# Probs x v four chunks at a time, and projections spread over the chunks, in a two-layer attention kernel

### What does this kernel compute?

```python
for Wqkv, bqkv, Wp, bp in (layer0, layer1):
    xn = group_norm(x, 32)                       # x: (2, 256, 1024)
    q, k, v = split(Wqkv @ xn + bqkv)            # 8 heads of 32 channels
    p = softmax(q.T @ k / sqrt(32), axis=-1)     # (1024, 1024) for each head
    x = x + Wp @ concat_heads(v @ p.T) + bp
```

### What does the change do?

Probs x v runs after chunks 3 and 7, four chunks of probs each time, and lags one chunk instead of two (LEFT). A projection bank's matmuls are dealt out in two or three shares, each after a chunk of its own; none comes after chunk 3 or 7. Their readers (evac, split, residual), the statistics and the normalizations of the next image are placed anew. From chunks 1, 2, 3, 5, 6 and 7 the scores for the maxima come ahead of the others. The transposed maxima go into the other acc bank.

```diff
 EARLY_AT = {
-    0: ((3, 6), (4, 0), (4, 1, 0), (4, 1, 1)),
-    1: ((4, 2), (4, 2), (4, 3, 0), (4, 3, 1)),
-    2: ((4, 4), (4, 6), (4, 7, 0), (4, 7, 1)),
-    3: ((5, 0), (5, 0), (5, 1, 0), (5, 1, 1)),
-    4: ((5, 2), (5, 4), (5, 5, 0)),
-    5: ((5, 6), (5, 6), (5, 7, 0)),
-    6: ((6, 0), (6, 2), (6, 3, 0)),
-    7: ((6, 4), (6, 4), (6, 5, 0)),
-    8: ((6, 6), (7, 0), (7, 1, 0), (7, 1, 1)),
-    9: ((7, 2), (7, 4), (7, 5, 0), (7, 5, 1)),
+    0: (((4, 0), (4, 1), (4, 2)), (4, 3, 0), (4, 3, 1)),
+    1: (((4, 4), (4, 5), (4, 6)), (4, 7, 0), (4, 7, 1)),
+    2: (((5, 0), (5, 1), (5, 2)), (5, 3, 0), (5, 3, 1)),
+    3: (((5, 4), (5, 5)), (5, 5, 1), (5, 6, 0)),
+    4: (((5, 6), (6, 0)), (6, 1, 0)),
+    5: (((6, 1), (6, 2)), (6, 3, 0)),
+    6: (((6, 4), (6, 5)), (6, 6, 0)),
+    7: (((6, 6), (7, 0)), (7, 1, 0)),
+    8: (((7, 1), (7, 2)), (7, 3, 0), (7, 3, 1)),
+    9: (((7, 4), (7, 5), (7, 6)), (7, 7, 0), (7, 7, 1)),
 }
 LATE_AT = {
-    10: ((0, 0), (0, 0), (0, 1, 0), (0, 1, 1)),
-    11: ((0, 2), (0, 4), (0, 5, 0), (0, 5, 1)),
+    10: (((0, 0), (0, 1), (0, 2)), (0, 3, 0), (0, 3, 1)),
+    11: (((0, 4), (0, 5), (0, 6)), (0, 7, 0), (0, 7, 1)),
 }
 OUT_AT = {
-    0: ((1, 0), (1, 2), (1, 3, 0)),
-    1: ((1, 4), (1, 4), (1, 5, 0)),
-    2: ((1, 6), (1, 6), (1, 7, 0)),
-    3: ((2, 0), (2, 0), (2, 1, 0)),
+    0: (((1, 1), (1, 2)), (1, 3, 0)),
+    1: (((1, 4), (1, 5), (1, 6)), (1, 7, 0)),
+    2: (((2, 0), (2, 1), (2, 2)), (2, 3, 0)),
+    3: (((2, 4), (2, 5)), (2, 6, 0)),
 }
...
-STATS_AT = {0: (1, 3, 1), 1: (1, 5, 1), 2: (1, 7, 1), 3: (2, 1, 1)}
-AGGREGATE_AT, MEAN_AT, DEVIATION_AT, SECOND_AT = (2, 2, 0), (2, 3), (2, 4, 0), (2, 4, 0)
-VARIANCE_AT, VAR_AT = (2, 5), (2, 6, 0)
-ROOT_BEFORE = (2, 5)
+STATS_AT = {0: (1, 3, 1), 1: (1, 7, 1), 2: (2, 3, 1), 3: (2, 6, 1)}
+AGGREGATE_AT, MEAN_AT, DEVIATION_AT, SECOND_AT = (2, 7, 0), (3, 0), (3, 0, 1), (3, 0, 1)
+VARIANCE_AT, VAR_AT = (3, 1), (3, 1, 1)
+ROOT_BEFORE = (3, 1)
...
-NORMED_AT = [((3, 0, 0), (3, 1, 0)), ((3, 1, 1), (3, 2, 0)),
-             ((3, 3, 0), (3, 4, 0)), ((3, 5, 0), (3, 6, 0))]
-LOW_AFTER = [(3, 1), (3, 2), (3, 3), (3, 4)]
-
-
-AV_AT = {1: (-2, -1), 3: (0, 1), 5: (2, 3), 7: (4, 5)}
-LEFT = 2
+NORMED_AT = [((3, 3, 0), (3, 4, 0)), ((3, 4, 1), (3, 5, 0)),
+             ((3, 6, 0), (3, 7, 0)), ((3, 7, 1), (4, 1, 0))]
+LOW_AFTER = [(3, 4), (4, 1), (4, 2), (4, 3)]
+
+
+AV_AT = {3: (-1, 0, 1, 2), 7: (3, 4, 5, 6)}
+LEFT = 1
+SCORE_FIRST = (0, 4)
...
 def at_step(table, part, where):

-    return [k for k, steps in table.items() if steps[part] == where]
+    return [k for k, steps in table.items() if steps[part:part + 1] == (where,)]
+
+
+def shares(table, where):
+
+    return [(k, n, len(steps[0])) for k, steps in table.items() for n, at in enumerate(steps[0]) if at == where]
...
             if isinstance(i, int) and i == 0 and h == 0:
                 return misc[0:CHUNKS, 0:P]
-            return acc[h % 2][0:CHUNKS, TQ:TQ + P]
+            return acc[(h + 1) % 2][0:CHUNKS, TQ:TQ + P]
...
@@ -588,10 +593,10 @@
                                     wait(act, den_mm, n)
                             nc.scalar.activation(probs[:, c, HALF * u:HALF * u + HALF], score_bank(i, h, c, u)[:, :], ACT.Exp,
                                                  scale=SCALE).then_inc(exp_done, 1)
-                            for k in at_step(LATE_AT, 2, (h, c, u)):
+                            for k in at_step(LATE_AT, 1, (h, c, u)):
                                 evac(i, k, None, None)
                             if not last:
-                                for k in at_step(EARLY_AT, 2, (h, c, u)):
+                                for k in at_step(EARLY_AT, 1, (h, c, u)):
                                     evac(i + 1, k, layer_next, v_next)
                                 for half, steps in enumerate(NORMED_AT):
                                     for a in range(2):
...
                 if prev:
                     pe.wait_ge(*prev)
+                if not (isinstance(m, int) and m < 3):
+                    pe.wait_ge(rden_done, 2 * (m - 2))
                 nc.tensor.transpose(max_bank(i, h), neg_max[:, h % 2, :], idn[:, :]).then_inc(max_tr, 1)

             def times_values(i, h, c):
...
@@ -883,6 +890,7 @@
                 if c == 0:

                     wait(pe, head_done, n - 1)
+                    pe.wait_ge(max_evac, HEADS * ITERS if isinstance(n, int) and n == HEADS * ITERS - 1 else n + 2)
                 if h == 0 and c % 4 == 0:

                     wait(pe, v_in[c // 4], 16 * i)
...
@@ -909,51 +917,64 @@
                     if c == order[-1]:
                         mm.then_inc(den_mm, 1)

-            def products(where, w_parts, x_parts, start, stop, w_moves=False):
+            def products(where, w_parts, x_parts, first, at_end, share, w_moves=False):
+

                 pairs = [(w_parts[0], x_parts[0])] if len(w_parts) == 1 else [
                     (w_parts[a].bitcast(F32R), x_parts[b].bitcast(F32R)) for a, b in ((0, 0), (0, 1), (1, 0))]
+                mm = None
                 for n, (w_part, x_part) in enumerate(pairs):
-                    still, moving = (x_part, w_part) if w_moves else (w_part, x_part)
-                    mm = nc.tensor.matmul(where, still, moving, start=start and n == 0,
-                                          stop=stop and n == len(pairs) - 1)
+                    if n in share:
+                        still, moving = (x_part, w_part) if w_moves else (w_part, x_part)
+                        mm = nc.tensor.matmul(where, still, moving, start=first and n == 0,
+                                              stop=at_end and n == len(pairs) - 1)
                 return mm

-            def project(i, k, part, layer, prev, prologue=False):
+            def share_of(n, of, total, group, size):
+
+                return [m - size * group for m in range(total * n // of, total * (n + 1) // of)
+                        if m // size == group]
+
+            def project(i, k, n, of, layer, prev, prologue=False):

                 kind, tile, u = PROJ_ORDER[k]
                 whole = isinstance(i, int) and i == 0
-                if k < 4:
-
-                    pe.wait_ge(xn_whole if whole else xn_split,
-                               NORMED.index((part, u)) + 1 + (0 if whole else 4 * (i - 1)))
-                if k == EARLY and part == 0:
+                size = 1 if whole else 3
+                if k == EARLY and n == 0:

                     pe.wait_ge(late_in, 16 * CT * (i + 1))

-                if part == 0 and prev:
+                if n == 0 and prev:
                     pe.wait_ge(*prev)
                 where = proj_bank(k, prologue)
                 if kind == "qk":
                     col = {0: 0, 1: 2, 2: 1, 3: 3}[tile] * P
-                    if k < EARLY:
-                        w_parts = ([whole_weights(layer, part)[:, col:col + P]] if whole
-                                   else [w[:, layer, part, col:col + P] for w in (ws_hi, ws_lo)])
-                    else:
-                        w_parts = [whole_late(part)] if whole else [w[:, part, :] for w in (w_late_hi, w_late_lo)]
-                    x_parts = ([whole_norm(part, u)] if whole
-                               else [x[:, part, HALF * u:HALF * u + HALF] for x in (xn_hi, xn_lo)])
-                    mm = products(where[:, :], w_parts, x_parts, part == 0, part == 1)
+                    for t in range(CT):
+                        share = share_of(n, of, CT * size, t, size)
+                        if k < 4 and 0 in share:
+
+                            pe.wait_ge(xn_whole if whole else xn_split,
+                                       NORMED.index((t, u)) + 1 + (0 if whole else 4 * (i - 1)))
+                        if k < EARLY:
+                            w_parts = ([whole_weights(layer, t)[:, col:col + P]] if whole
+                                       else [w[:, layer, t, col:col + P] for w in (ws_hi, ws_lo)])
+                        else:
+                            w_parts = [whole_late(t)] if whole else [w[:, t, :] for w in (w_late_hi, w_late_lo)]
+                        x_parts = ([whole_norm(t, u)] if whole
+                                   else [x[:, t, HALF * u:HALF * u + HALF] for x in (xn_hi, xn_lo)])
+                        mm = products(where[:, :], w_parts, x_parts, t == 0, t == CT - 1, share)
                 else:
-                    s = P * (2 * tile + part)
-                    for t in range(CT):
-                        mm = products(where[:, C * part:C * part + C],
-                                      [whole_weights(layer, t)[:, 2 * C:3 * C]] if whole
-                                      else [w[:, layer, t, 2 * C:3 * C] for w in (ws_hi, ws_lo)],
-                                      [whole_norm(t, s // HALF)[:, s % HALF:s % HALF + P]] if whole
-                                      else [x[:, t, s:s + P] for x in (xn_hi, xn_lo)],
-                                      t == 0, t == CT - 1, w_moves=True)
```

(80 more changed lines are left out.)

### What did one profiled run look like?

How to read it: one execution, slowest core, us unless ns; L and a number is a source line. 1 busy time by engine, 2 the same in 40 slices (tenths; PEclk the granted TensorE clock), 3 DMA queues, 4 the chain that set the end, 5 groups by cost and what they waited for, 6 DMA issues and landing times.

```text
span 601.3 us, 12767 instructions
## 1 busy us (share of the span) xinstructions
PE 561.1 (93%) x4210; PEld 341.2 (57%) x4210; DVE 448.1 (75%) x774; ACT 346.5 (58%) x664; POOL 459.8 (76%) x226
## 2 busy tenths in 40 slices
PE   3979999999999999899997999899999999999995
PEld 3645544566665565466664566456666556555454
DVE  4387897777778898777786688878777788887534
ACT  2614565765566555856664555675566555666681
POOL 1603888987887878987887687889788887989891
PEclk9998988999999999999998899899999999999999
DMA  7431223123333421233331332312233532233002
GB/s 295 104 82 28 54 54 70 37 72 72 71 71 115 91 61 28 64 89 72 71 72 58 89 72 64 77 47 56 60 72 72 140 72 53 68 103 78 19 19 89
DMA packets 25236, 44.80 MB, mean 75 GB/s; under 512 B 5968, under 2 KB 16208, under 8 KB 25168
## 3 DMA queue, kind: packets, MB, share of 16 engines
q1 hardware_dynamic: 25168, 43.94, 29.2%
HBM read 4.33 MB, written 2.10 MB: 11 GB/s over the span
## 4 chain that ended last, share of the span: by engine, by line
PE 69%; DVE 16%; issue 5%; ACT 3%; POOL 2%; DMA 1%; DVEq 0%; SPq 0%; POOLq 0%; ACTq 0%
PE score_t L849 18%; PE acc L890 17%; PE score_q L866 16%; PE misc L918 10%; DVE max_part L643 8%; PE acc L907 5%; DVE rden L663 4%; POOL psums L492 2%; ACT probs L589 2%; DVE qk L723 1%; DVE xs L685 1%; DMA bs<-in_bias 1%; DVE acc L671 1%; PE score_t L918 1%; ACT ws_hi L566 1%
## 5 line engine op out<-in xcount | busy, mean ns | idle before, releaser
L643 DVE TENSOR_REDUCE max_part<-score_q 128x1 f32<-128x512 f32 x512 | 329.4, 678 | 111.5 <-PE score_q L866 109.2
L589 ACT ACTIVATE probs<-score_t 128x512 f32<-128x512 f32 x496 | 280.4, 597 | 200.5 <-PE score_t L849 185.4
L492 POOL TENSOR_TENSOR psums<-psums,probs 128x1024 f32<-128x1024 f32 x148 | 352.6, 2382 | 15.8 <-ACT probs L589 0.9
L866 PE MATMUL score_q<-k_stack,q_stack 96*128 96x512 f32 x512 | 209.2, 423 | 15.6 <-DVE max_part L643 14.9
L849 PE MATMUL score_t<-q_stack,k_stack 97*128 97x512 f32 x496 | 215.2, 436 | 7.1 <-ACT probs L589 4.2
L492 POOL TENSOR_TENSOR psums<-probs 128x1024 f32<-128x1024 f32 x32 | 76.4, 2387 | 92.7 <-ACT probs L589 92.1
L849 PEld LDWEIGHTS score_t<-q_stack,k_stack 97*128 97x128 f32 x496 | 94.3, 191 | 83.9 <-issue 37.2
L890 PE MATMUL acc<-probs,v_now 128*32 128x256 f32 x2048 | 139.9, 391 | 0.0
L866 PEld LDWEIGHTS score_q<-k_stack,q_stack 96*128 96x128 f32 x512 | 99.0, 194 | 51.6 <-DVE max_part L643 33.8
L890 PEld LDWEIGHTS acc<-probs,v_now 128*32 128x32 f32 x2048 | 54.2, 110 | 65.8 <-issue 38.0
L663 DVE RECIPROCAL rden<-acc 128x128 f32<-128x128 f32 x62 | 58.5, 947 | 11.6 <-PE acc L907 11.6
(11 more groups left out here) (116 smaller groups left out, 394.0 us busy)
## 6 DMA issues: line engine op xcount, KB each, us to landing
q_stack<-qk_hi SPq DMA_DIRECT2D x64, 128.0 KB, 2.3
k_stack<-qk_hi SPq DMA_DIRECT2D x64, 128.0 KB, 2.3
attn<-head_out SPq DMA_DIRECT2D x124, 64.0 KB, 2.0
q_stack<-qk SPq DMA_DIRECT2D x32, 128.0 KB, 2.3
k_stack<-qk SPq DMA_DIRECT2D x32, 128.0 KB, 2.4
v_now<-v_next SPq DMA_DIRECT2D x6, 512.0 KB, 2.9
xs<-in_x SPq DMA_DIRECT2D x4, 512.0 KB, 6.9
probs<-in_w SPq DMA_DIRECT2D x4, 512.0 KB, 7.2
```

The costliest lines, as they stand in the source:

```text
L492: nc.gpsimd.tensor_tensor(total, probs[:, 0, :] if a == 1 else total, probs[:, a, :], ALU.add).then_inc(sum_done, 1)
L589: nc.scalar.activation(probs[:, c, HALF * u:HALF * u + HALF], score_bank(i, h, c, u)[:, :], ACT.Exp, scale=SCALE).then_inc(exp_done, 1)
L643: nc.vector.tensor_reduce(max_part[:, h % 2, k:k + 1], score_q[(UNITS * h + k) % MAXBANKS][:, :], AX_X, ALU.max, negate=True).then_inc(max ...
L866: nc.tensor.matmul(score_q[g % MAXBANKS][:, :], q_stack[0:PARTS, slot, P * c:P * c + P], k_stack[0:PARTS, slot, HALF * u:HALF * u + HALF], ...
```

### How fast was the old version?

| | |
|---|---|
| median of 3 runs | 600.41 us (599.9 to 602.67) |
| profiled execution, its own time | 603.07 us |
| span of the profile | 601.3 us, granted TensorE clock 0.979 |
| busy: TensorE matmuls | 561.1 us (93%) |
| busy: VectorE | 448.1 us (75%) |
| busy: GpSimd | 459.8 us (76%) |
| busy: ScalarE | 346.5 us (58%) |
| chain that ended last | PE 69%, DVE 16%, issue 5%, ACT 3%, POOL 2% |

### Faster or slower?

Run time went up by 8.4%.

The kernel with the change takes 652.22 us (median, 651.36 to 652.6) and the kernel before 600.77 us (599.9 to 602.67): a ratio of 1.0842, 95% interval 1.0819 to 1.0866. The profiled execution took 651.36 us; its span is 649.6 us, and the mean granted TensorE clock fell from 0.979 to 0.940. The clock records of the traces hold two levels alone, full and half (2.4 and 1.2 GHz), so that is 2 x (1 - 0.979) x 601.3 = 25 us at the lower level before and 78 us after.

What follows compares the result with a forecast made beforehand. TensorE was taken to pace most heads, VectorE the rest. A new wait of about 1.0 us per head stood against 0.68 saved; -6 us in heads with two banks or more and +11 without projections gave net +5: 605 us, range 588 to 617.

Steps and rivals of the forecast that it cites:

- the right sign: Whole kernel: a net rise of 5 us to 605 us; chances slower 0.52, faster 0.34, within 0.5% 0.14.
- A group's entry and exit: Each probs x v group on TensorE: 0.14 us to enter, 0.20 to leave; 64 fewer at 0.34 gain TensorE 21.8 us.
- VectorE needs 5.86 us from the first score to the last maxima matmul: Chunks 4 to 7: TensorE arrives after 4.8 us, so a new wait of about 1.0 us per head, against 0.68 saved.
- Heads with two banks or more of projections: These heads about break even or gain some, with shares in all gaps and readers after chunk 3 or 7: -6 us.
- head 3 on ScalarE: Head 3's normalizations get pressed into its second half on ScalarE; no size of its own given.
- Heads with no projections: First iteration three, next two head 3, last three: lose matmuls once hidden in the wait, about 1.4 us each, +11.
- The way to the other side: Whole kernel: even spread removes today's waits on VectorE, most of 0.34 us per group is kept, about 588 us; faster 0.34.

### Why was the prediction wrong?

The prediction gave 605 us for a measured 652.2, with the right sign and a rise of 4.2 us where 51.5 was measured.

The main cause is the long groups. With the groups, their lag and the order of the scores put back and nothing else changed, the kernel took 611.5 us, so that the long groups cost 652.2 - 611.5 = 40.7 of the 51.5 us. A group of four chunks of probs x v after chunks 3 and 7 takes away the group after chunk 5, under which VectorE worked through its two reciprocals and the product. TensorE now waits for VectorE there in most heads, and it spends more time at 1.2 GHz.

Beside it stand two faults of the new tables. With GpSimd making the low halves of the norm before head 4's sums, and nothing else changed, the kernel took 628.1 us, 24.1 less; with a chunk of distance between the banks of heads 5 and 6 as well, 618.5 us, another 9.7 less. With both faults mended and short groups it took 589.3 us, so there the long groups cost 29.2 us. With both mended, long groups, the denominators moved into the group and both reciprocals under it, it took 585.9 us, 32.6 less than the 618.5 without that move; the recorded waits of the maxima matmuls for VectorE fell from 15.5 to 2.8 us and the time at 1.2 GHz from 44 to 22 us.

The costs do not add: the long groups with all the old tables took 656.2 us, more than the whole change. The early reciprocals were tried only with long groups and both faults mended. So how the other 11.5 of the 40.7 us part between VectorE's chain and what the groups do to the tables' waits is open, and so is what early reciprocals would give with short groups.

Step by step:

- A group's entry and exit cost 0.34 us, and 64 groups fewer save TensorE 21.8 us. The price held at the full clock: 32 matmuls take 1.86 us where twice 16 took 2.00, and one slow score of 0.43 us is gone. The Trainium skill (TensorEngine Tiling (Array Packing), Key Properties) says that changing the tiling mode drains TensorE; the trace is in line with that, with 0.20 us more on the first full-width score after the 32-column matmuls, though it does not show a drain as such.
- VectorE needs 5.86 us from the first score to the last maxima matmul and TensorE 4.8, so about 1.0 us of wait per head, against 0.68 saved. Right in mechanism, and in size where six projection matmuls lie in the stretch: 5.79 us on the chain with the reciprocals behind the group, 4.89 us with them under it. In heads without projections the difference is 1.6 us (5.85 and 4.24 by the matmuls' starts). What the prediction left out is that such waits came with falls of the clock.
- Heads with two banks or more of projections break even or gain, -6 us on them in all. This step failed, and it is most of the miss. The stretches from head 3 to head 7 grew by 47.3 us over three iterations; with the long groups and the old tables they grew by 17.9 us, with the new tables and short groups by 24.8. The prediction took an evenly spread share as work that can always start. It did not follow what each share waits for: the second share of the first bank waits 5.0 us, three times, for a low half of the norm, which GpSimd had behind a sum of head 4's own probs; banks 4, 5, 7 and 8 start in the chunk after the last share of the bank before and wait for its reader, 2.0 and 0.8 us. Where it named the cost of moving the normalizations (head 3 on ScalarE), it put no number on it: head 3 to 4 is still at 60.6 us with both faults mended and long groups, 51.7 with short ones, 50.3 before. The gain of 6 us came in no kernel: from head 3 to head 7 the one with both faults mended is 16.0 us over the kernel before, and with short groups too it is 3.4 us over it.
- Heads with no projections lose about 1.4 us each. Right at the full clock and low without it: four stretches of the last iteration grew from 58.4 to 67.1 us, 2.2 each. The first of them, which saw no fall of the clock, grew by 1.35 us (14.88 to 16.23); the other three hold a fall each.
- The clock stood in no term. The time at 1.2 GHz went from 25 to 78 us; it was 76 us with the long groups and the old tables, and 29 with the new tables and short groups. If TensorE paced all of that time, the 53 us more cost half of themselves, 26 us, which makes it an upper bound. The Trainium skill (TensorE: Matmul & The Clock Gate, A second HAM failure mode: psum-queue depth-cycling) tells of a kernel whose short idle times between groups of matmuls made the clock go up and down; the trace of the kernel with the change is in line with that, with idle times of 0.2 to 0.5 us between scores from 261 to 267 us and the clock at its lower level for most of 265 to 272 us.
- The way to the other side was that the even spread takes away today's waits on VectorE and most of the 0.34 us per group is kept, about 588 us. The first half is true of the spreading: with the new tables and short groups, TensorE's waits on VectorE before a maxima matmul fell from 14.9 to 6.0 us. With the long groups they are back at 15.6 us. That short groups with both faults mended took 589.3 us, near the 588, is chance, as that kernel saves no group.

### What carries over to other kernels?

Before merging small groups of a pacing engine to save its switches, list what the other engines finish under each group: the group that goes may be the cover of another engine's serial work, and that work then has to move under the group that stays. When shares of a shared bank are spread, follow for each share its producer and the reader of the bank before, in the order of their own queues. Price a new wait of TensorE with the clock as well: look at the granted clock in the stretch behind it. And when a wait's total is the same before and after a change of two parts, look at each part alone: here one took 9 us of it away and the other brought them back.

### What did the runs show of the hardware?

Short waits came ahead of a fall of the clock. In the kernel with the long groups and the old tables, TensorE was busy 4.92 of 6.00 us before one, with no single recorded wait over 0.84 us, and the 4.5 us after it ran at a mean granted clock of 0.62. With the new tables and short groups a wait of 3.8 us, in a stretch where TensorE was busy 2.18 of 6.00 us, was followed by a mean of 0.62 over 4 us and then by full speed:

```profile
258.00:264.00 6.00, 2.18 (x21) 1.20 (x10) 0.30 (x1) 1.31 (x3) 3.56 (x2) 0.97 0.59 134
264.00:268.00 4.00, 4.00 (x22) 2.57 (x24) 2.77 (x4) 2.30 (x5) 2.74 (x2) 0.62 0.02 5
268.00:272.00 4.00, 4.00 (x49) 2.63 (x41) 1.89 (x3) 1.75 (x4) 4.00 (x3) 1.00 0.00 0
```

A group of 32 of the 32-column matmuls takes 1.86 us at 2.4 GHz and 3.46 to 3.57 us in stretches at or near 1.2 GHz. So where the clock falls just ahead of such a group, as at 215 us of the kernel with the long groups and the old tables, the group costs 1.6 us more.
